# Two layers of cross-attention and experts on eight cores: input transfers asked for behind others, and batch 0's keys without line products

## The diff under test

Six things are altered together.

1. SyncE waits until `second` (the layer-0 query and value weights) has landed before it issues `late` and `attn_w`, and until batch 1's context (with batch 1's x) has landed before it issues the experts.
2. The keys of batch 0, layer 0, have no line product. The delta row is copied by two small DMAs into the zeroed `shift_sb`, and VectorE adds it with the bias (`first_keys`) where ScalarE read the bank before.
3. `key0:0` stands ahead of `xT1:0,0`, `v0:0` behind it, and `v0:1` leaves the opening for the place behind `q:0,1,0`.
4. ScalarE instead of VectorE copies the first transposed x (`turned(0, 0)`), VectorE the second.
5. `key1` is two pieces of one product each, in the same bank.
6. The fills are spread anew, and the three lists are in another order all along, with some reads of banks moved between ScalarE and VectorE.

```diff
-fill:16,3,0 v0:0 fill:1,7,1 xT1:0,0 key0:0 q:0,0,1 q:0,0,0 v0:1 fill:2,0,2 fA:1 fA:0 fA:3 fA:2 fBq:0 fT:0 fT:1 fB:0,0 fB:0,1 fB:1,0
-fS:0,0 fS:0,1 fS:0,2 fS:0,3 xT1:0,1 fS:1,0 fS:1,1 fS:1,2 fS:1,3 q:0,1,0 key0:1 wo:0,0 value:1 A:0,1 xT2:0,0 lg:0,0 H:0,0,0,0
+fill:15,3,0 key0:0 fill:1,6,1 xT1:0,0 v0:0 fill:3,6,2 q:0,0,1 q:0,0,0 fill:4,3,3 fA:1 fA:0 fA:3 fA:2 fBq:0 fT:0 fT:1 fB:0,0 fB:0,1
+fB:1,0 fS:0,0 fS:0,1 fS:0,2 fS:0,3 xT1:0,1 fS:1,0 fS:1,1 fS:1,2 fS:1,3 q:0,1,0 v0:1 key0:1 wo:0,0 value:1 A:0,1 xT2:0,0 lg:0,0
...
@@ sync
             sp.dma_start(second_sb[:, :], second).then_inc(in_second, 16)
             sp.dma_start(ctx_sb[:, CTX0 + P:N_CTX], ctx_w[:, CTX0 + P:N_CTX]).then_inc(in_ctx[1], 16)
+            sp.wait_ge(in_second, 16)
             sp.dma_start(late_sb[:, :], late).then_inc(in_late, 16)
             sp.dma_start(attn_w_sb[:, :], attn_w).then_inc(in_attn_w, 16)
+            sp.wait_ge(in_ctx[1], 16)
             for layer in range(LAYERS):
@@ tensor
                     for place in range(2):
-                        at = L_PLACE + place * P
-                        pe.matmul(bank_of(piece)[:, columns(place)], attn_weight(0, f"k{place}"), ctx_t[:, tokens(b)],
-                                  start=True, stop=False)
-                        last = pe.matmul(bank_of(piece)[:, columns(place)], line_sb[:, at:at + P],
-                                         line_sb[:, L_DELTA + b * P:L_DELTA + (b + 1) * P], start=False, stop=True)
+                        last = pe.matmul(bank_of(piece)[:, columns(place)], attn_weight(0, f"k{place}"), ctx_t[:, tokens(b)],
+                                         start=True, stop=b == 0)
+                        if b:
+                            at = L_PLACE + place * P
+                            last = pe.matmul(bank_of(piece)[:, columns(place)], line_sb[:, at:at + P],
+                                             line_sb[:, L_DELTA + P:L_DELTA + 2 * P], start=False, stop=True)
@@ scalar
+            act.wait_ge(shift_zeros, 1)
+            for place in range(2):
+                act.dma_start(shift_sb[SHIFT_ROWS[place]:P:HROWS, place, :],
+                              lines[0:1, L_DELTA:L_DELTA + P].broadcast_to([HG, P])).then_inc(in_first_shift, 16)
...
-            load_table(ACT.Exp, 2); keys(0); first_query(0); first_query(2); first_maxima_turned(); first_exponential(0, 0)
+            load_table(ACT.Exp, 2); turned(0, 0); first_query(0); first_query(2); first_maxima_turned(); first_exponential(0, 0)
@@ vector
+            def first_keys():
+
+                piece = ("key0", 0)
+                dve.wait_ge(*full(piece))
+                dve.wait_ge(in_first_shift, 32)
+                for place in range(2):
+                    ins = dve.scalar_tensor_tensor(out=k_tile[:, 0, place, tokens(0)], in0=bank_of(piece)[:, columns(place)],
+                                                   scalar=early_sb[:, E_KB + place:E_KB + place + 1], in1=shift_sb[:, place, :],
+                                                   op0=ALU.add, op1=ALU.add)
+                ins.then_inc(reading(piece), 1)
...
+            dve.memset(shift_sb[:, :, :], 0.0).then_inc(shift_zeros, 1)
...
-            normalise(0, 0, 0); query_biases(0); turned(0, 0); first_values(0); query_biases(1); statistics(0, 0, 1)
-            first_query(1); aggregate(0, 0, 1); first_values(1); guard_variance(0, 0, 1); first_query(3); first_maxima(0)
-            first_maxima(1); add_attention_bias(0, 0); first_queries_with_maxima(); normalise(0, 0, 1); first_denominators(0)
+            normalise(0, 0, 0); query_biases(0); first_keys(); query_biases(1); first_values(0); first_query(1)
+            statistics(0, 0, 1); first_query(3); first_maxima(0); first_maxima(1); add_attention_bias(0, 0); aggregate(0, 0, 1)
+            guard_variance(0, 0, 1); first_queries_with_maxima(); normalise(0, 0, 1); add_attention_bias(0, 1)
```

More of the change, by code:

```diff
@@ L85 @@
[L85 to L92, removed]
@@ new lines @@
+fB:1,0 fS:0,0 fS:0,1 fS:0,2 fS:0,3 xT1:0,1 fS:1,0 fS:1,1 fS:1,2 fS:1,3 q:0,1,0 v0:1 key0:1 wo:0,0 value:1 A:0,1 xT2:0,0 lg:0,0
+H:0,0,0,0 H:0,0,0,1 key1:0 key1:1 H:0,0,5,0 mT:0,1 Y:0,0,0,0 H:0,0,5,1 H:0,0,1,0 B:0,1,0 H:0,0,4,0 Y:0,0,1,0 H:0,0,4,1 O:0,1,0
+D:0,1,0 D:0,1,1 O:0,1,1 D:0,1,2 D:0,1,3 O:0,1,2 O:0,1,3 H:0,0,1,1 Y:0,0,0,1 H:0,0,2,0 wo:0,1 H:0,0,2,1 Y:0,0,1,1 H:0,0,3,0 Y:0,0,2,0
+gT:0,0 Y:0,0,2,1 H:0,0,3,1 H:0,0,6,0 Y:0,0,4,0 xT2:0,1 Y:0,0,3,0 Y:0,0,4,1 lg:0,1 H:0,0,6,1 Y:0,0,3,1 H:0,1,0,0 gb:0,0 H:0,0,7,0
@@ new lines @@
+Y:0,0,5,0 Y:0,0,5,1 H:0,0,7,1 Y:0,0,6,0 Y:0,0,7,0 Y:0,0,6,1 Y:0,0,7,1 H:0,1,1,0 H:0,1,0,1 gT:0,1 Y:0,1,0,0 H:0,1,2,0 H:0,1,2,1
+Y:0,1,0,1 xT1:1,0 H:0,1,4,0 H:0,1,4,1 q:1,0,0 Y:0,1,2,0 H:0,1,5,0 H:0,1,1,1 Y:0,1,2,1 A:1,0 H:0,1,3,0 H:0,1,3,1 Y:0,1,1,0 Y:0,1,4,0
+Y:0,1,1,1 Y:0,1,4,1 H:0,1,7,0 mT:1,0 H:0,1,7,1 Y:0,1,3,0 Y:0,1,3,1 B:1,0,0 H:0,1,6,0 H:0,1,5,1 Y:0,1,5,0 O:1,0,0 D:1,0,0 D:1,0,1
+D:1,0,2 O:1,0,1 D:1,0,3 O:1,0,2 O:1,0,3 Y:0,1,5,1 gb:0,1 H:0,1,6,1 wo:1,0 Y:0,1,6,0 Y:0,1,7,0 Y:0,1,6,1 Y:0,1,7,1 xT2:1,0 H:1,0,0,0
@@ new lines @@
+lg:1,0 H:1,0,0,1 xT1:1,1 H:1,0,1,0 q:1,1,0 H:1,0,1,1 Y:1,0,1,0 H:1,0,2,0 A:1,1 H:1,0,2,1 Y:1,0,0,0 H:1,0,3,0 H:1,0,3,1 Y:1,0,0,1
+H:1,0,4,0 mT:1,1 H:1,0,4,1 Y:1,0,1,1 H:1,0,5,0 B:1,1,0 H:1,0,5,1 gT:1,0 Y:1,0,2,0 Y:1,0,2,1 O:1,1,0 D:1,1,0 O:1,1,1 D:1,1,1 D:1,1,2
+D:1,1,3 O:1,1,2 O:1,1,3 Y:1,0,3,0 Y:1,0,3,1 Y:1,0,4,0 wo:1,1 H:1,0,6,0 Y:1,0,5,0 H:1,0,6,1 Y:1,0,4,1 H:1,0,7,0 Y:1,0,5,1 xT2:1,1
+H:1,0,7,1 gb:1,0 lg:1,1 H:1,1,0,0 H:1,1,0,1 Y:1,0,6,0 Y:1,0,6,1 H:1,1,1,0 Y:1,1,0,0 H:1,1,1,1 Y:1,1,0,1 Y:1,1,1,0 H:1,1,2,0
@@ L96 @@
+H:1,1,2,1 Y:1,1,1,1 Y:1,0,7,0 H:1,1,3,0 Y:1,1,2,0 gT:1,1 Y:1,0,7,1 H:1,1,3,1 Y:1,1,3,0 H:1,1,4,0 Y:1,1,2,1 H:1,1,4,1 Y:1,1,3,1
+H:1,1,5,0 Y:1,1,4,0 H:1,1,5,1 Y:1,1,4,1 H:1,1,6,0 Y:1,1,5,0 H:1,1,6,1 gb:1,1 H:1,1,7,0 Y:1,1,5,1 H:1,1,7,1 Y:1,1,6,0 Y:1,1,6,1
+Y:1,1,7,0 Y:1,1,7,1
 """
@@ L107, in banks_of @@
     if kind == "key1":
-        return (7,)
+        return () if at[0] else (7,)
     if kind == "value":
@@ L162, in unfinished @@
         return at[0] % 2 == 1
+    if kind == "key1":
+        return at[0] == 0
     if kind == "fS":
@@ L215, in build @@
         ident = ident_sb[:, :]
+        shift_sb = sb("shift_sb", [P, 2, P])
         line_sb, b2_sb = sb("line_sb", [P, N_LINES]), sb("b2_sb", [P, LAYERS * P])
@@ L251, in build @@
         out_done = sem("out_done")
-        line_zeros = sem("line_zeros")
+        line_zeros, shift_zeros, in_first_shift = sem("line_zeros"), sem("shift_zeros"), sem("in_first_shift")
         warm_ready, b2_zeros, ident_ready = sem("warm_ready"), sem("b2_zeros"), sem("ident_ready")
@@ L385, in run @@
                     pe.wait_ge(in_ctx[b], 16)
-                    if b == 0:
+                    if b:
                         pe.wait_ge(in_lines, 16)
                     for place in range(2):
-                        at = L_PLACE + place * P
-                        pe.matmul(bank_of(piece)[:, columns(place)], attn_weight(0, f"k{place}"), ctx_t[:, tokens(b)],
-                                  start=True, stop=False)
-                        last = pe.matmul(bank_of(piece)[:, columns(place)], line_sb[:, at:at + P],
-                                         line_sb[:, L_DELTA + b * P:L_DELTA + (b + 1) * P], start=False, stop=True)
+                        last = pe.matmul(bank_of(piece)[:, columns(place)], attn_weight(0, f"k{place}"), ctx_t[:, tokens(b)],
+                                         start=True, stop=b == 0)
+                        if b:
+                            at = L_PLACE + place * P
+                            last = pe.matmul(bank_of(piece)[:, columns(place)], line_sb[:, at:at + P],
+                                             line_sb[:, L_DELTA + P:L_DELTA + 2 * P], start=False, stop=True)
                     last.then_inc(attn_full, 1)
@@ L398, in run @@
                     pe.wait_ge(in_ctx[1], 16)
[L399 to L402, removed]
+                    place, = piece[1:]
+                    last = pe.matmul(bank[7][:, place * T:(place + 1) * T], attn_weight(1, f"k{place}"), ctx_t, start=True, stop=True)
+                    if place:
+                        last.then_inc(attn_full, 1)
                 elif kind == "v0":
@@ L595, in late_keys @@
                 piece = ("key1", 0)
-                act.wait_ge(*full(piece))
+                act.wait_ge(*full(("key1", 1)))
                 for place in range(2):
@@ L676, in _ @@
             act.wait_ge(pool_step, 2)
-            load_table(ACT.Exp, 2); keys(0); first_query(0); first_query(2); first_maxima_turned(); first_exponential(0, 0)
-            first_exponential(0, 2); first_exponential(1, 0); first_exponential(1, 2); turned(0, 1); queries(0, 1); keys(1)
-            stream(0, 0); hidden_units(0, 0, 0, 0); hidden_units(0, 0, 0, 1); hidden_units(0, 0, 5, 0); late_keys()
-            router_exponential(0); hidden_units(0, 0, 1, 0); exponential(0, 1, 1); exponential(0, 1, 0)
@@ L681, in _ @@
[L681 to L685, removed]
```

(86 more changed lines are left out.)

11 lines of the change are left out of this document (removed).

## The program it belongs to

```python
# 16 batches of 128 tokens, width 128; xcond has 16 heads of width 8
x = x + xcond(layernorm(x), ctx, ctx, tau, delta, L0 weights)
x = x + experts(layernorm(x), L0 weights)     # 8 experts 128 -> 512 -> 128, relu, top 2
x = x + xcond(layernorm(x), ctx, ctx, tau, delta, L1 weights)
x = x + experts(layernorm(x), L1 weights)     # the same with gelu

# xcond
qh, kh, vh = heads(q @ Wq.T + bq), heads(k @ Wk.T + bk), heads(v @ Wv.T + bv)
scores = (qh . kh) * tau + delta              # delta is one value per batch and key token
a = softmax(scores / sqrt(8))
return (a . vh) @ Wo.T + bo

# experts
g = top-2 of softmax(x @ Wg + bg), renormalised; others 0
return sum_e g[e] * (act(x @ W1[e] + b1[e]) @ W2[e] + b2[e])
```

## The kernel as it stood

| what | value |
|---|---|
| time, median of 3 runs (lowest to highest) | 104.22 us (102.37 to 104.24) |
| the profiled execution | 102.37 us, span 100.6 us |
| TensorE products busy | 93.7 us (93%), 1076 of them |
| VectorE busy | 63.9 us (64%) |
| ScalarE busy | 54.3 us (54%) |
| DMA | 9.99 MB, nearly all in the first third of the span |
| granted TensorE clock | 0.998 to 1.000 on all cores |

### Profiler output for the unedited kernel

One profiled execution on the slowest core, in us unless ns is written; L12 is line 12 of the kernel. 1 busy time (PEld: TensorE's weight loads), 2 busy tenths in 40 slices (PEclk: granted clock), 3 DMA queues, 4 the chain that ended last, 5 costly groups with the idle time before them and its releaser, 6 DMA issues.

```text
span 100.6 us, 2868 instructions; the slowest of 8 cores (99.8 to 100.6 us)
## 1 busy us (share of the span) xinstructions
PE 93.7 (93%) x1076; PEld 85.6 (85%) x1076; DVE 63.9 (64%) x224; ACT 54.3 (54%) x153; POOL 10.6 (11%) x21
## 2 busy tenths in 40 slices
PE   5977899889999999999999998999999999999990
PEld 4565587679999999999998897899989999999990
DVE  6559826798675567885976867879805716632131
ACT  0541195257734926835425821747899357864740
POOL 7602000200000110020000012600000206000000
DMA  2899999999999300000000000000000000000000
GB/s 44 186 256 289 313 332 349 336 298 331 347 345 324 122 3 0 0 0 7 0 0 7 0 3 0 7 0 0 0 7 0 0 0 7 0 26 3 0 7 26
DMA packets 3503, 9.99 MB, mean 99 GB/s; under 512 B 401, under 2 KB 1185, under 8 KB 3490
## 3 DMA queue, kind: packets, MB, share of 16 engines
q1 hardware_dynamic: 3328, 9.60, 30.3%
q10 hardware_dynamic: 162, 0.21, 0.8%
HBM read 9.68 MB, written 0.13 MB: 98 GB/s over the span
## 4 chain that ended last, share of the span: by engine, by line
PE 86%; DVE 4%; issue 3%; DMA 3%; POOL 1%; ACT 0%
PE banks L565 29%; PE banks L558 29%; PE banks L490 3%; PE banks L503 3%; PE banks L526 3%; PE banks L515 3%; DMA early_sb<-early 3%; PE banks L473 2%; PE banks L427 2%; PE banks L421 2%; PE banks L535 1%; DVE max_cols L797 1%; POOL rstd L347 1%; PE banks L390 1%; PE banks L392 1%
## 5 line engine op out<-in xcount | busy, mean ns | idle before, releaser
L660 ACT ACTIVATE hidden<-banks,late_sb 128x128 f32<-128x128 f32 x104 | 31.2, 369 | 20.6 <-PE banks L558 20.3
L558 PE MATMUL banks<-xt,w_sb 128*128 128x128 f32 x256 | 37.8, 280 | 0.0
L565 PE MATMUL banks<-w_sb,hidden 128*128 128x128 f32 x256 | 35.8, 277 | 0.0
L558 PEld LDWEIGHTS banks<-xt,w_sb 128*128 128x128 f32 x256 | 32.8, 192 | 0.8 <-issue 0.2
L565 PEld LDWEIGHTS banks<-w_sb,hidden 128*128 128x128 f32 x256 | 31.9, 192 | 0.5 <-issue 0.4
L347 POOL TENSOR_TENSOR rstd<-var_eps,minus_half 128x1 f32<-128x1 f32 x8 | 4.4, 550 | 69.9 <-DVE var_eps L733 69.9
L943 DVE SCALAR_TENSOR_TENSOR ctx_sb<-banks,gates_wide,ctx_sb 128x128 f32<-128x128 f32 x16 | 5.6, 350 | 8.7 <-PE banks L565 8.5
L815 DVE TENSOR_REDUCE max_wide<-banks 128x4 f32<-128x512 f32 x12 | 7.6, 683 | 1.8 <-PE banks L490 1.8
L927 DVE TENSOR_SCALAR hidden<-banks,late_sb 128x128 f32<-128x128 f32 x24 | 7.2, 343 | 2.4 <-PE banks L558 2.4
L628 ACT ACTIVATE probs<-banks 128x512 f32<-128x512 f32 x12 | 6.3, 600 | 3.4 <-PE banks L503 3.4
L943 DVE SCALAR_TENSOR_TENSOR early_sb<-banks,gates_wide,early_sb 128x128 f32<-128x128 f32 x16 | 5.6, 349 | 3.9 <-PE banks L565 3.3
(11 more groups left out here) (116 smaller groups left out, 107.6 us busy)
## 6 DMA issues: line engine op xcount, KB each, us to landing
w_sb<-experts SPq DMA_DIRECT2D x16, 512.0 KB, 15.1
attn_w_sb<-attn_w SPq DMA_DIRECT2D x1, 384.0 KB, 6.8
late_sb<-late SPq DMA_DIRECT2D x1, 272.0 KB, 5.7
ctx_sb<-ctx_w ACTq DMA_DIRECT2D x1, 192.0 KB, 2.8
second_sb<-second SPq DMA_DIRECT2D x1, 192.0 KB, 2.9
ctx_sb<-ctx_w SPq DMA_DIRECT2D x1, 128.0 KB, 5.7
early_sb<-early SPq DMA_DIRECT2D x1, 74.0 KB, 2.6
out<-early_sb SPq DMA_DIRECT2D x1, 64.0 KB, 1.6
```

Source lines behind the costliest of these rows:

```text
L558: last = pe.matmul(bank_of(piece)[:, columns(n)], w_sb[:, layer, e, columns(2 * half + n)], xt2[:, b, :], start=True, stop=True)
L565: last = pe.matmul(y_of(layer, b, e), hidden_of(layer, b, e)[:, c, :], w_sb[:, layer, e, FF + c * P:FF + (c + 1) * P], start=c == 0, stop= ...
L660: ins = act.activation(hidden_of(layer, b, e)[:, c, :], bank_of(piece)[:, columns(n)], (ACT.Relu, ACT.Gelu)[layer], bias=late_sb[:, C_B1 + ...
```

## Measured

Change in run time: +0.98%.

| | before | after |
|---|---|---|
| time, median (lowest to highest) | 104.2 us (102.37 to 104.64, 12 runs) | 103.3 us (102.99 to 104.26, 12 runs) |
| ratio of the times, after to before | | 1.0098, 95% interval 1.0054 to 1.0141: 1% slower |
| profiled execution, its span | 102.37 us, 100.6 us | 102.99 us, 101.3 us |
| TensorE, VectorE, ScalarE busy | 93.7, 63.9, 54.3 us | 94.0, 64.0, 55.1 us |

The two medians alone mislead: seven of the 12 runs before, at 104.2 to 104.6 us, are of a slower kind, which all ratios here leave out and in which, where the spans of this kernel's cores are on record, one or more cores come about 2 us late. The ratio compares the other five, at 102.4 to 102.8 us, with all 12 of the changed kernel, although five of those, at 103.7 to 104.3 us, also hold a core at 102.0 to 102.5 us.

The account below looks back on a forecast made before the run. TensorE, with no idle time from 40 to 60 us, was taken as the bound, so gains could come only in batch 0's opening attention. 104.2 - 0.8 (opening) - 0.2 (order) = 103.2 us, range 101.3 to 104.2 us.

Parts of the forecast that it names:

- The wait in the opening: Batch 0's opening attention: VectorE's first query scaling stood behind batch 1's statistics; freed, the maxima start near 8.05 us, 0.8 earlier.
- the price of VectorE's two keys: Batch 0's opening on VectorE: two keys at about 0.35 us each, ahead of the query scaling starting near 6.8 us.
- A second step of the opening: Batch 0's opening on TensorE: the query follows the transposed x at once and is ready near 6.4 us.
- their lag behind the scaled query: Batch 0's opening: the two maxima keep their lag of 0.9 us after the query scaling, which ends at 7.2 us.
- The order of the rest: The reshuffled lists beyond the opening: counted as 0.2 us gained, with a doubt of 0.5 us.
- The strongest way to the other side: Layer 0: experts asked for 2 to 3 us later starve TensorE, about 105.5 us; slower by over 2% got 0.05.
- The sum: Whole kernel: 104.2 us less 0.8 for the opening and 0.2 for the order gives 103.2 us.

## Afterwards

### Why the prediction was wrong

**The main cause.** The changed kernel is slower (ratio 1.0098, 1.0054 to 1.0141; 0.7 us where no core comes late) because its new order of the three engines' lists costs 0.56 us after the opening, on every core, while the opening, which should have paid, gains nothing on the slowest core (its first maxima start at 8.98 us, 8.87 before). With the old order put back behind the new opening, the stretch from the first expert product to the end took 79.7 us again, as before, against 80.3 in the changed kernel.

**The wait in the opening was read rightly on one core, and what took its place was missed.** The forecast had the first maxima at 8.05 us and 0.8 us earlier than 8.87, as VectorE's first query scaling would no longer stand behind batch 1's statistics. One core did that (8.09); the slowest started at 8.98. The step that failed is the price of VectorE's two keys: the forecast counted their work, 0.35 us each, and put their wait for two small copies of the shift at nothing. On four of the eight cores these landed only at 6.2 to 6.5 us, over 3 us after ScalarE's queue had issued the second at 2.98, and on the slowest core VectorE stood 1.04 us. With the copies not waited for, the first maxima started at 7.60 to 8.70 us. The page before had the means: its early transfers landed 2.6 to 5.7 us after their issue, so copies issued near 2 us land, by this estimate, at 4.6 to 7.7, around the 5.4 us at which VectorE is free for the keys. The Trainium skill, in "DMA: Bandwidth & Descriptors" under "Latency and other measured facts", puts the HBM access latency at 0.2 us on average and 2 us under high load. The trace agrees that landings vary: one and the same pair of small copies had landed by 5.6 us on one core and at 6.5 on another of the same execution. How much of that was access latency no run here shows.

A second step of the opening failed with it: the query was to follow the transposed x at once and be ready near 6.4 us. In the new list batch 0's values product and three fills stand between (0.63 and 0.75 us on the slowest core), and the query product started there at 6.57 us, against 6.28 before. With the copies not waited for, this held the three cores whose maxima came at 8.52 to 8.70 us. And the maxima did not keep their lag behind the scaled query: 0.88 us became 1.08.

**The metric is the slowest of eight cores.** The forecast read one core's timeline and moved it by 0.8 us. What was cut was a wait that ended last on that core (VectorE's for batch 1's context, 1.05 us); on three others TensorE had waited 0.7 to 1.3 us for the query weights instead. The eight starts of the maxima were 8.17 to 8.87 us before (median 8.63) and 8.09 to 9.00 after (median 8.64).

**The order of the rest was counted as 0.2 us gained, with a doubt of 0.5; it lost 0.56.** The argument was that TensorE had no waits left to recover there. That holds for gains and not for losses. The loss has two parts of known size. About 0.25 us is the order itself: with the new order behind the old opening the stretch took 80.0 us. It shows at the second norm of batch 0 in layer 1, where TensorE runs out of other products. PE rows of the kernel before, core 1:

```profile
61.06 0.30 PE L421 MATMUL banks<-ident_sb,xn 128*128 128x128 f32 x1
61.77 0.36 PE L541 MATMUL banks<-late_sb,xt 128*128 128x8 f32 x2 [0.41 <-ACT xt L646]
...
63.35 0.30 PE L421 MATMUL banks<-ident_sb,xn 128*128 128x128 f32 x1 [0.23 <-DVE xn L737]
```

of the new order behind the old opening, core 0:

```profile
60.84 0.30 PE L421 MATMUL banks<-ident_sb,xn 128*128 128x128 f32 x1 [0.43 <-DVE xn L738]
```

and of the changed kernel, core 6:

```profile
61.74 0.30 PE L428 MATMUL banks<-ident_sb,xn 128*128 128x128 f32 x1 [0.43 <-DVE xn L745]
...
62.46 0.68 PE L565 MATMUL banks<-xt,w_sb 128*128 128x128 f32 x4 [0.41 <-ACT xt L655]
```

TensorE stands 0.43 us for the normalised x, where before it still had products to do and did not stand, and 0.41 us for the transposed copy, as before. Counted from the first expert product (20.81, 20.34 and 20.95 us), the first of these products starts at 40.25 us before, at 40.50 with the new order behind the old opening and at 40.79 in the changed kernel, and from there to the end all three take 39.5 to 39.6 us: the whole loss lies ahead of it. The first quarter of a microsecond is there already where VectorE starts the reciprocal of that attention (36.07 us before, 36.32 in both others). TensorE's idle time alone would mislead: behind the old opening it stood as long from 60 to 68 us as in the changed kernel (1.09 us, 0.64 before) and lost half as much.

The other 0.3 us is a stall of VectorE of 0.47 us with its inputs ready, just ahead of the same norm; twelve tiny memsets ahead of it, in idle time, removed it and brought the stretch from 80.3 to 79.95 us. An instruction transfer of 8 KB starts 0.64 to 0.96 us after the instruction that the stall delays, and comes 4 to 5 us earlier when the memsets are put in. A page of the Trainium skill, "Runtime: NRT & Kernel Launch" under "Instruction fetch mechanics", says that an engine's instruction memory is refilled in blocks of 256 instructions and that the cost of a boundary is mostly hidden. The runs fit a boundary that is not hidden, with two limits: VectorE was going again before the transfer began, and behind the old opening the transfer comes as well (59.52 us on core 0) with no such stall. What VectorE does in the 0.47 us stays open.

**The strongest way to the other side was the wrong one.** The experts' blocks, asked for later, were to starve TensorE, at 105.5 us. In the changed kernel's profile no core waited for an expert. With SyncE's two waits added alone to the old kernel the ratio was 0.9963 (0.9899 to 1.0026), though one of eight cores waited 1.28 us for a block. The danger is real, on a single core and of that size; it is not what made the result.

**The sum began from the wrong base.** It took 0.8 and 0.2 us off 104.2 us, the median of three times of which two were 104.2, while the timeline that it read belongs to the third, of 102.37; without a late core the old kernel takes 102.4 to 102.8. That the median after, 103.3, lies beside the forecast 103.2 is luck: the gain in the opening and the gain by the order both missed, and from the same base the direction was the opposite.

**What stays open.** Where no core comes late the loss is 0.7 us, of which the order makes 0.56. The ratio says 1.0 us, as it holds the five executions of the changed kernel with a core at 102.0 to 102.5 us. Two of these cores show a mean clock of 0.983; at half the clock that is a stretch of about 3.5 us, an estimate from 0.983 of 102 us. These executions have no trace. With the old order behind the same opening six of ten executions had a core at 0.983 or 0.984, and none of 22 of the old kernel on that chip, whose late cores (102.0 to 102.7 us) read 0.998 or more. That the new opening brings the lower clock is likely by this, and its path isn't shown. Whether it makes late cores more or less frequent on the whole isn't shown either.

### What to carry to other kernels

Moving a term from an engine's product to a small copy trades work that is sure for a landing that isn't: price the latest landing on any core, and ask what else stands behind it in that engine's stream. With eight cores and a maximum over them, a cut wait pays only if it is the last one on the slowest of them, and which core that is changes with the wait. When a change also reorders a tuned schedule, compare the rest from a common event to the end on every core first; here this one subtraction parted the opening from the rest, and the same order behind the old opening parted the rest in two.
